# Decoder layer with two attentions and a routed feed-forward: each set of scores signals its first two banks by themselves

### What does this kernel compute?

```python
x = layernorm(x + linear_attention(x))            # causal, relu features
x = layernorm(x + cross_attention(x, ctx, ctx))   # softmax, |i - j| <= 64
x = layernorm(x + routed_ffn(x))                  # top-1 of 8 experts, capacity 641

# linear attention
q, k = relu(q) + 1e-6, relu(k) + 1e-6
out = (q . cumsum(k v)) / max(q . cumsum(k), 1e-6)

# cross attention
scores = where(abs(i - j) > 64, -inf, q k^T / sqrt(8))
y = softmax(scores) v
```

### Which lines change?

For each set a new semaphore is signalled by the last mask of round 0. The readers of the first half wait for it in place of the semaphore of the whole set; the readers of the second half wait as before. No instruction is added, removed or moved.

```diff
             by_head("s1", ...)
-            causal_masks(0)
+            causal_masks(0).then_inc(s1_half, 1)
             causal_masks(1).then_inc(s1_full, 1)
...
-            window_masks("s2", 0)
+            window_masks("s2", 0).then_inc(s2_half, 1)
             window_masks("s2", 1).then_inc(s2_full, 1)
...
-            window_masks("s2t", 0)
+            window_masks("s2t", 0).then_inc(s2t_half, 1)
             window_masks("s2t", 1).then_inc(s2t_full, 1)
...
         def op_s1e(b, half):
-            act.wait_ge(s1_full, b + 1)
+            act.wait_ge(s1_full if half else s1_half, b + 1)
...
         def op_p(b, half):
-            act.wait_ge(s2t_full, b + 1)
+            act.wait_ge(s2t_full if half else s2t_half, b + 1)
...
         def op_mx(b, half):
-            dve.wait_ge(s2_full, b + 1)
+            dve.wait_ge(s2_full if half else s2_half, b + 1)
```

More of the change, by code:

```diff
@@ L257, in decoder @@
         s1_full = sem("s1_full")
+        s1_half = sem("s1_half")
         s1_out = [sem(f"s1_out{k}") for k in range(2)]
@@ L264, in decoder @@
         s2_full = sem("s2_full")
+        s2_half = sem("s2_half")
         mx_out = [sem(f"mx_out{k}") for k in range(2)]
@@ L267, in decoder @@
         s2t_full = sem("s2t_full")
+        s2t_half = sem("s2t_half")
         p_out = [sem(f"p_out{k}") for k in range(2)]
```

### What does the profiler show before the change?

How to read it: one execution, slowest core, us unless ns; L and a number is a source line. 1 busy time by engine, 2 the same in 40 slices (tenths; PEclk the granted TensorE clock), 3 DMA queues, 4 the chain that set the end, 5 groups by cost and what they waited for, 6 DMA issues and landing times.

```text
span 462.8 us, 21014 instructions
## 1 busy us (share of the span) xinstructions
PE 422.4 (91%) x7874; PEld 338.1 (73%) x7874; DVE 351.2 (76%) x1671; ACT 268.2 (58%) x655; POOL 259.3 (56%) x375
## 2 busy tenths in 40 slices
PE   8889999999999999999999999999875999999960
PEld 7667777777777777777777777777554788888750
DVE  4366677888888888889888888887875277778751
ACT  4455666766777776677776667777553333344400
POOL 5423355666556666555666655665454046756763
PEclk9999999999999999999999999999995999999995
DMA  4800000011011101000101100000114223334100
GB/s 134 277 15 14 16 17 23 27 32 33 26 26 38 27 26 38 26 26 26 38 27 32 32 27 14 15 16 16 31 30 126 87 86 107 104 103 132 36 22 15
DMA packets 25719, 22.50 MB, mean 49 GB/s; under 512 B 3606, under 2 KB 21072, under 8 KB 25620
## 3 DMA queue, kind: packets, MB, share of 16 engines
q1 hardware_dynamic: 23284, 16.96, 12.6%
q0 software_dynamic: 2336, 4.20, 2.9%
HBM read 12.13 MB, written 9.58 MB: 47 GB/s over the span
## 4 chain that ended last, share of the span: by engine, by line
PE 63%; ACT 18%; issue 10%; POOL 5%; DVE 2%; POOLq 0%; ACTq 0%; DVEq 0%
PE banks L598 24%; PE banks L654 13%; ACT arena L908 7%; PE banks L880 7%; PE banks L606 7%; ACT arena L1042 6%; ACT arena L907 4%; PE banks L591 4%; PE banks L837 2%; PE banks L666 1%; PE banks L567 1%; POOL out_x L525 1%; PE banks L862 1%; POOL rs L458 1%; POOL rs L516 1%
## 5 line engine op out<-in xcount | busy, mean ns | idle before, releaser
L1186 DVE TENSOR_REDUCE mx<-banks 128x8 f32<-128x1024 f32 x64 | 78.0, 1219 | 20.4 <-PE banks L606 20.4
L441 POOL TENSOR_TENSOR rs<-ve,minus_half 128x1 f32<-128x1 f32 x32 | 18.3, 571 | 105.2 <-DVE ve L1153 105.2
L654 PE MATMUL banks<-arena,V 128*32 128x128 f32 x2048 | 70.4, 278 | 1.1 <-ACT arena L937 0.9
L937 ACT ACTIVATE arena<-banks 128x1024 f32<-128x1024 f32 x64 | 62.1, 1021 | 15.8 <-PE banks L606 15.8
L907 ACT ACTIVATE arena<-banks,first_half 128x512 f32<-128x512 f32 x64 | 44.1, 689 | 46.3 <-PE banks L606 46.3
L1042 ACT ACTIVATE arena<-banks,b1T 128x321 f32<-128x321 f32 x64 | 33.8, 529 | 51.9 <-PE banks L862 51.3
L654 PEld LDWEIGHTS banks<-arena,V 128*32 128x32 f32 x2048 | 52.5, 110 | 11.1 <-issue 6.3
L525 POOL DMA_INDIRECT out_x<-ot,idx x40 | 40.6, 1014 | 24.0 <-DVE ot L1490 15.6
L598 PE MATMUL banks<-x1T,CE 32*128 32x128 f32 x1024 | 37.7, 282 | 4.6 <-ACT arena L908 0.6
L598 PE MATMUL banks<-QE,kT 32*128 32x128 f32 x1024 | 37.5, 282 | 3.3 <-DVE mx L1186 1.3
L472 POOL DMA_INDIRECT expert_in<-x,sidx x32 | 35.3, 1102 | 9.4 <-issue 5.8
(11 more groups left out here) (175 smaller groups left out, 1027.9 us busy)
## 6 DMA issues: line engine op xcount, KB each, us to landing
w_sb<-in_L_ffn_W SPq DMA_DIRECT2D x16, 256.0 KB, 3.1
expert_in<-zeros SPq DMA_DIRECT2D x10, 266.5 KB, 3.7
EB<-expert_in SPq DMA_DIRECT2D x8, 325.0 KB, 4.1
X<-in_x SPq DMA_DIRECT2D x32, 64.0 KB, 1.9
C<-in_ctx SPq DMA_DIRECT2D x32, 64.0 KB, 2.6
out_x<-fb SPq DMA_DIRECT2D x32, 64.0 KB, 1.5
out_x<-ot,idx POOLq DMA_INDIRECT x40, 2.2
b2b<-in_L_ffn_b SPq DMA_DIRECT2D x1, 512.0 KB
```

Of the source, the lines that this page charges most:

```text
L654: mm = pe.matmul(bank(name)[VW * s:VW * (s + 1), half * P:(half + 1) * P], V[:, h, :], scored[:, h // NA, h % NA, :], start=q == 0, stop=q ...
L937: nc.scalar.activation(P2[b % 2][:, 2 * half:2 * half + 2].rearrange("p j a t -> p j (a t)"), pair("s2t", half), ACT.Exp, scale=SCALE).the ...
L1186: v.tensor_reduce(mx[b % 2][:, 8 * half:8 * half + 8].rearrange("p (j a) -> p j a", a=NA), pair("s2", half).rearrange("p j (a t) -> p j a ...
```

### How fast was the old version?

| | |
|---|---|
| median of 3 runs | 465.3 us (464.34 to 465.38) |
| profiled execution: its own time | 464.53 us |
| span in its profile | 462.8 us |
| granted TensorE clock, mean | 0.972 |
| TensorE matmul busy | 422.4 us (91%) |
| TensorE weight load busy | 338.1 us (73%) |
| VectorE busy | 351.2 us (76%) |
| ScalarE busy | 268.2 us (58%) |
| GpSimd busy | 259.3 us (56%) |
| chain that ended last | PE 63%, ACT 18%, issue 10%, POOL 5%, DVE 2% |

### Faster or slower?

Change in run time: -1.4%.

| | before | after |
|---|---|---|
| median | 463.98 us, 8 runs (463.47 to 465.38) | 457.76 us, 7 runs (457.04 to 458.40) |
| ratio, 95% interval | 1 | 0.9859 (0.9843 to 0.9875) |
| span of the profiled execution | 462.8 us | 455.7 us |
| granted TensorE clock, mean | 0.972 | 0.971 |
| one round in the steady part | 10.05 us | 9.83 us |

The last four rows are differences of the starts of TensorE's weight loads in the timeline, as most rounds have them. Two rounds of before are longer: 10.21 us, and 10.10 us for the one that ends at 205.02 us, which the prediction was read from. From 24 to 309 us the granted clock is 1.00 before and after, so the shorter round is not a matter of the clock. Twenty-nine rounds, from the s1 load at 24.31 to that at 315.71 before and from 24.08 to 309.17 after, went from 291.40 to 285.09 us.

What follows compares the result with a forecast made beforehand. TensorE, nearly full, sets the attention stage's 10.10 us period, with the transposed scores' load its one longer wait; 0.12 us for each of some 31 batches saves 3.8 us, giving 461.5 us, range 459.5 to 464.8.

Steps and rivals of the forecast that it cites:

- first mechanism: Self-attention scores to transposed scores: ScalarE starts about 0.15 us earlier, so the transposed scores' load gains 0.12 us a batch.
- VectorE's earlier start on the maxima: Maxima over the cross scores: VectorE's 0.29 us of idle is slack, since nothing on TensorE waits for them there.
- The exponentials: ScalarE's exponentials: their 0.41 us of idle is slack, so an earlier start gains nothing on TensorE.
- Signals within the masks costing TensorE time: Masks on TensorE: signals break the quadrants' overlap, 0.05 us for each of 96, 4.8 us lost; slower had 0.08.
- The second limit, the chain of x1: From y1's transpose through GpSimd to x1's transpose: not shortened, slack 0.1 to 0.2 us; if it holds already, 465 us.

### Why was the prediction wrong?

**Main cause of the outcome.** The change took 6.2 us off the median, ratio 0.9859, because two of its three signals each shorten a wait of TensorE in every round by about 0.11 us: the transposed scores wait for ScalarE to empty the banks of the self-attention scores, and the self-attention scores wait for VectorE's first maximum over the cross scores. With the signal for the self-attention scores alone the kernel took 461.68 us against 465.07, with that for the cross scores alone 461.68 us as well; each brings the round from 10.05 to 9.94 us, and both together to 9.83 us.

**Direction and first mechanism: right.** The forecast was faster, through an earlier start of ScalarE and so an earlier load of the transposed scores, 0.12 us a round. With this signal alone the stretch in question fell from 3.91 to 3.80 us, 0.11 us. ScalarE starts 0.10 us earlier against the masks, where 0.15 us was forecast. The forecast's 3.8 us for this term is near the 3.4 us that it gave.

**The step that failed** is the sentence that VectorE's earlier start on the maxima is slack because "nothing on TensorE waits for them there". The load of the self-attention scores did: its gap was 0.28 us, 0.08 above the 0.20 us that the load keeps when nothing holds it, and it lay 0.33 us behind the end of the first maximum in round after round. The forecast called the wait of the transposed scores the only one longer than a usual boundary, while the same view had that of the self-attention scores at 5.1 us in 18 rounds, filed under "issue"; a wait without a named releaser was taken for no wait. The page before names the releaser from one early round: "3.3 <-DVE mx L1186 1.3" in the row of the matmuls `banks<-QE,kT`. The banks would have shown it too. The forecast's picture was that the second half of a set is what the next user of its banks waits for; of the cross scores it is the first half, in banks 3 and 4, that the self-attention scores claim next. The 0.11 us is 0.08 of gap and 0.03 in the loads behind it (1.01 to 0.98 us). Times 30 rounds it is 3.3 us, which added to the forecast's 3.8 gives 7.1 us saved, against 6.2 measured. The forecast of 461.5 us (range 459.5 to 464.8) lacked this term. Of the 3.7 us between it and the measured 457.76 us, 1.3 us come from its base, a median of 465.3 us over 3 runs that 8 runs put at 463.98; the other 2.4 us are missing gain.

**The exponentials: right.** With their signal alone the ratio was 0.9990 (0.9975 to 1.0005).

**Signals within the masks costing TensorE time: not borne out.** The forecast's danger was 0.05 us for each of 96 signals, 4.8 us in all; no run shows such a term. The stretch that holds the masks of the transposed scores takes 3.01 us with and without the signal. The Trainium skill, "TensorE: Matmul & The Clock Gate", section "The cost: per-tile semaphore tail", says that increments on concurrent tiles serialize, at 26.3 ns each in its model of the tail; an estimate by that page would be 3 x 30 x 0.026 = 2.4 us lost. The trace doesn't show it: with a single further increment in eight masks the stretch is no longer.

**The second limit, the chain of x1: reached, without a visible loss.** The forecast gave the normalised rows x1, which GpSimd makes and TensorE transposes, a slack of 0.1 to 0.2 us. The time from GpSimd's end to TensorE's load went from 0.22 to 0.12 us. What is left is the way between the engines and no slack: the wait is over 0.04 us behind GpSimd's end, and the load comes 0.08 us later, in nearly every round. So the slack was about 0.11 us and is used up: with the signal for the self-attention scores alone the time is 0.12 us too, with that for the cross scores alone it is still 0.22 us. It did not cap this gain in the steady rounds (1.74 us from the load of the transposed scores to that of x1, before and after); whether it would cap a further one was not tried.

### What carries over to other kernels?

A gap without a named releaser is no proof that nothing was waited for: list who claimed the resource last, and see over several rounds whether the start keeps a fixed distance from the end of some instruction. When a consumer reads in halves, signal by halves at each place where the producer later waits to reuse the banks, and count every such place, not only the longest wait. On the waiting side, put the wait that is fulfilled last at the end of the row and wait once for each semaphore; that alone brought the round from 10.05 to 9.94 us here (ratio 0.9901, 0.9866 to 0.9935), as the early signal at the same place did. And a constant distance from another engine's end can be the bare way between the engines: before it is counted as slack, compare it with the shortest one seen.

### What did the runs show of the hardware?

A row of semaphore waits ahead of a load becomes separate instructions on TensorE's queue. Here there were three, of which two carry two waits each, and the load carries one more. Each of the two behind the first delayed the load by about 0.11 us though its waits were fulfilled (records at 224.824, 224.935 and 225.041 us, the load at 225.117 us). In the kernel with the waits of the self-attention scores put in another order, the records that stood ahead of the last one passed while TensorE still had loads in hand (one at 141.977 us, between the loads of the values) and no longer delayed the load. With one record behind it, the way from another engine's end to TensorE's load is 0.12 us: from VectorE in the early rounds of that kernel, and from GpSimd in nearly every round after the change. The Trainium skill, "Perfetto Trace Analysis", section "Identifying Dependency Chains", says that separate semaphore instructions may stand ahead of an instruction that waits on several engines; the trace agrees, with three such records ahead of one load, and adds their price.
